# Routing steps taken three in a row in the half steps of a scan: a language-model tower on one Trainium2 core

## The chip, the cores and the metric

The kernel runs on one core of a Trainium2 chip. The metric is the device time of one execution in microseconds (us). Three runs of the kernel before gave 928.35, 929.38 and 933.91 us; the median, 929.38 us, is the time before. A further execution, with the profiler on, is the one that every row below comes from.

## The reference

Tokens (32 rows of 128, 4096 in all) go through three stages. Cut to what matters:

```python
# level: running count of brackets, clipped to 0..31, one of 32 embedding rows
h = level_emb[levels] * 0.15
# selective scan over the 128 tokens of a row; 256 channels x 16 states
for t in tokens:
    s = exp(A * dt[t]) * s + dt[t] * B[t] * x[t]
    y[t] = sum(s * C[t])
h = h + layernorm((y + D * x) * silu(z) @ w_out.T + b_out + residual) * gamma + beta
# mixture of experts: 8 experts, the 2 best of each token, each expert with CAP places
logits = layernorm(h) @ router_w.T
top_v, top_i = top_k(softmax(logits), 2)
for k in range(2):
    pos = (number of earlier tokens that chose top_i[:, k])
    keep = pos < CAP
    out += gate * keep * expert(top_i[:, k], layernorm(h))     # 256 -> 1024 -> gelu -> 256
h = h + out
```

The routing of a token is what the change is about: which two experts (the choice), and which row of each expert's region the token is sent to (its place, which needs the running count over all tokens ahead of it).

## The kernel before, in words

The 4096 tokens are cut into 8 chunks of 512. The 256 x 16 states lie on 128 partitions in 32 parts; two parts make a group, so a chunk has 16 groups (PG). Every engine runs its own program, and all of them go through the same list of passes: `chunks(body)` calls `body(c, ...)` for c = 0 to 10. This text calls it pass c. A pass has 32 half steps q, and group g of chunk c belongs to the half steps 2g and 2g + 1. Nothing is reordered at run time, so where a call stands in `body` fixes its place in that engine's queue.

For each group:

- TensorE (PE) expands the decay arguments and the C values (`expand_ac`, L1650 and L1651) and the inputs (`expand_b`, L1689 and L1690) from tables into PSUM. It stands one to two groups ahead of the scan. For the inputs there are two banks.
- ScalarE (ACT) takes exp of the decay arguments (`decay_a`, L863) and copies the C values (`copy_ca`, L874).
- VectorE (DVE) runs the scan over 512 columns (`scan`, L1221), in even half steps.
- GpSimd (POOL) multiplies the scan's results by the C values, the even tokens (`mul_even`, L718) and the odd ones (`mul_odd`, L742). For groups 4, 9 and 14 of a chunk VectorE does the even ones (L1227, half steps 9, 19 and 29), and POOL waits for it ahead of its L742.
- TensorE sums over the states, two groups at a time (`sum_states`, L1708).

A chunk's end comes in later passes. In pass c, VectorE works on chunk c-1 in `end_op`: statistics of the projection (L1247, half steps 12 to 15), `aggregate` and gamma (L1254 and L1275, 16 and 17), variance (L1258, 16), h (L1289, 23 and 24), statistics of h (L1247, 25 and 26), `aggregate` and variance again (27), and, in the next pass, the reciprocal and bias of the second norm (L1302, L1305, half steps 0 and 1). For each variance ScalarE has a square root, L902 and L905; these need another activation table than exp, so a table load of the square root and one of exp stand around each. L905 stands at ScalarE's half step 31, behind the exp and the copy of group 15 and ahead of the exp of the next chunk's group 0. TensorE's `expand_c` (L1660) for the next chunk waits for that exp, and the sum (L1708) and the inputs of group 0 (L1689) stand behind it. VectorE also makes the low halves of expert weights (`weight_lo`, L1243, half steps 3, 9, 15, 21 and 27 from pass 1 on), and the gating product `gate_z` (L1236, 7 and 23).

The routing of chunk cp is done by VectorE in pass cp + 2. It is written out as small steps, one step for each half of a half step: `routing(c - 2, q + GROUPS, 0)` is called behind the scan, and `routing(c - 2, q + GROUPS, 1)` at the end of the half step. `choose` has 13 steps (0 to 12; lines L1317 to L1355), and begins at half step 17 (S_CHOOSE is 49, counted from the pass before). `place` has 12 steps (0 to 11; L1363 to L1395), and begins at half step 25 (S_PLACE is 57). So the choice takes half steps 17 to 23, and the places take half steps 25 to 30. Nearly every step begins with `after()`, a wait for the last VectorE instruction that was counted. Most operations are on 32 to 128 numbers a partition.

Other engines are tied to the routing in three places. TensorE makes the logits (L1746) at its group 7 and the counts (L1754, L1755) at its group 11; the counts wait for step 9 of `choose`, and step 0 of `place` waits for the counts. POOL sends the rows of chunk cp to DRAM (`send`, L748) in pass cp + 3, one at each odd group, and waits for step 11 of `place` ahead of the first.

Pass 8 has no scan: it ends chunk 7's first half and routes chunk 6, and the first tiles of the experts are worked on between its half steps (`between`). In pass 9 chunk 7 is routed, at half steps 17 to 30 with nothing else between, and `final_list` follows. Then come the remaining tiles (`tile_steps`), in which TensorE's products L1789 to L1815 are nearly without a gap.

Of the kernel before, what the change touches and what calls it, by code (L numbers as in the profile page):

```python
# [60 lines left out]
def program(nc, x_tok, level_emb, w_inT, b_in, w_dtT, b_dt, a_log, w_BT, b_B, w_CT, b_C, d_skip,  # L61
# [5 lines left out]
    with ctx:  # L67
# [299 lines left out]
        def logit_bank(cp):  # L367
            return item_bank("L", cp, 0)[:, 0:TILES * NE].rearrange("p (j e) -> p j e", e=NE)

        def count_bank(cp):  # L370
            return item_bank("N", cp, 0)[:, 0:2 * P].rearrange("p (k f) -> p k f", k=2)[:, :, 0:TILES * 2 * NE]
# [76 lines left out]
        S_CHOOSE, S_PLACE = 2 * (L_STEP - PG) + 3, 2 * (N_STEP - PG) + 3  # L448
# [553 lines left out]
        def _(dve):  # L1002
# [3 lines left out]
            def done(ins):  # L1006
                ins.then_inc(vstep, 1)
                n[0] += 1

            def after():  # L1010
                dve.wait_ge(vstep, n[0])
# [301 lines left out]
            def first_max(src, k, i):  # L1313

                m = top[:, k, :]
                if i == 0:
                    done(v.tensor_reduce(m, src, AX.X, ALU.max))  # L1317
                elif i == 1:
                    done(v.tensor_tensor(eq[:, :, :], src, m.unsqueeze(2).to_broadcast([P, TILES, NE]), ALU.is_ge))
                elif i == 2:  # L1320
                    done(v.tensor_tensor_scan(cs[:, :], segmask[:, :], eq[:, :, :].rearrange("p j e -> p (j e)"), 0.0,
                                              ALU.mult, ALU.add))
                else:
                    return v.scalar_tensor_tensor(hot[:, :, k, :], cs[:, :].rearrange("p (j e) -> p j e", e=NE), 1.0,
                                                  eq[:, :, :], ALU.is_equal, ALU.mult)

            def choose(cp, i):
                if i == 0:
                    dve.wait_ge(b_ready, b_at["L", cp, 0] + 1)
                    v.tensor_copy(lg[:, :, :], logit_bank(cp)).then_inc(logit_taken, 1)  # L1330
                    return
                if i == 1:
                    dve.wait_ge(logit_taken, cp + 1)
                after()
                if i < 4:
                    first_max(lg[:, :, :], 0, i - 1)
                elif i == 4:
                    done(first_max(lg[:, :, :], 0, 3))
                elif i == 5:
                    done(v.scalar_tensor_tensor(lg2[:, :, :], hot[:, :, 0, :], -1.0e30, lg[:, :, :], ALU.mult, ALU.add))  # L1340
                elif i < 9:
                    first_max(lg2[:, :, :], 1, i - 6)
                elif i == 9:
                    first_max(lg2[:, :, :], 1, 3).then_inc(hot_ready, 1)
                elif i == 10:

                    dve.wait_ge(hot_ready, cp + 1)
                    done(v.tensor_tensor(top[:, 2, :], top[:, 0, :], top[:, 1, :], ALU.subtract))
                    done(v.tensor_tensor(dif[:, :, :], hot[:, :, 0, :], hot[:, :, 1, :], ALU.subtract))
                elif i == 11:  # L1350
                    done(v.tensor_tensor(payload[cp % 2][:, :, HID:HID + NE], dif[:, :, :],
                                         top[:, 2, :].unsqueeze(2).to_broadcast([P, TILES, NE]), ALU.mult))
                    done(v.tensor_scalar(tok_f[:, :], tok_f[:, :], float(CHUNK), None, ALU.add))
                else:
                    done(v.tensor_copy(payload[cp % 2][:, :, XW - 1:XW].bitcast(i32), tok_f[:, :].unsqueeze(2)))  # L1355

            CHOOSE_STEPS, PLACE_STEPS = 13, 12

            def place(cp, i):
                flat = "p j k e -> p j (k e)"  # L1360
                if i == 0:
                    dve.wait_ge(b_ready, b_at["N", cp, 0] + 1)
                    v.tensor_copy(counts[:, :, :], count_bank(cp)).then_inc(cnt_taken, 1)  # L1363
                    return
                if i == 1:
                    dve.wait_ge(cnt_taken, cp + 1)
                after()
                if i < 5:
                    done(v.tensor_tensor(seen[:, i, :], counts[:, 1, (i - 1) * 2 * NE:i * 2 * NE], seen[:, i - 1, :],
                                         ALU.add))  # L1370
                elif i == 5:

                    done(v.tensor_tensor(pos[:, :, :, :].rearrange(flat),
                                         counts[:, 0, :].rearrange("p (j f) -> p j f", j=TILES), seen[:, 0:TILES, :], ALU.add))
                elif i == 6:
                    done(v.tensor_copy(seen[:, 0, :], seen[:, TILES, :]))
                    done(v.tensor_scalar(kept[:, :, :, :].rearrange(flat), pos[:, :, :, :].rearrange(flat), float(CAP),
                                         None, ALU.min))
                    done(v.tensor_tensor(mul2[:, :, :, :].rearrange(flat), hot[:, :, :, :].rearrange(flat),
                                         pos[:, :, :, :].rearrange(flat), ALU.mult))  # L1380
                elif i == 7:
                    done(v.tensor_tensor(slot[:, :, :], kept[:, :, 0, :], kept[:, :, 1, :], ALU.add))
                    done(v.tensor_reduce(red2[:, :, :], mul2[:, :, :, :], AX.X, ALU.add))
                elif i == 8:
                    done(v.tensor_tensor(slot[:, :, :], slot[:, :, :],
                                         row_base[:, :].unsqueeze(1).to_broadcast([P, TILES, NE]), ALU.add))
                    done(v.tensor_scalar(drop[:, :, :], red2[:, :, :], float(CAP), DROP, ALU.is_gt, ALU.mult))
                elif i == 9:
                    for k in range(2):
                        done(v.tensor_tensor(mul1[:, :, k, :], hot[:, :, k, :], slot[:, :, :], ALU.mult))  # L1390
                elif i == 10:
                    done(v.tensor_reduce(red1[:, :, :], mul1[:, :, :, :], AX.X, ALU.add))
                else:

                    v.tensor_tensor(slot_i[cp % 2][:, :, :], red1[:, :, :], drop[:, :, :], ALU.add).then_inc(route_done, 1)  # L1395
                    dve.wait_ge(route_done, cp + 1)

            def routing(cp, q, odd):

                i = 2 * (q - S_CHOOSE) + odd  # L1400
                if 0 <= i < CHOOSE_STEPS:
                    choose(cp, i)
                i = 2 * (q - S_PLACE) + odd
                if 0 <= i < PLACE_STEPS:
                    place(cp, i)

            def early_list(i):

# [141 lines left out]
            def body(c, main, prev, prev2):  # L1550
                for q in range(GROUPS):
# [8 lines left out]
                    if prev:  # L1560
                        routing(c - 1, q, 0)
                    if prev2:
                        routing(c - 2, q + GROUPS, 0)
# [12 lines left out]
                    if prev:  # L1576
                        if q == S_GATE[1]:
                            gate_z(c - 1, 1)
                        end_op(c - 1, q)
                        routing(c - 1, q, 1)  # L1580
# [343 lines left out]
```

## Time and profile before

| | |
|---|---|
| median of three runs | 929.38 us |
| profiled execution | 927.28 us |
| its span, first to last instruction | 925.5 us |
| mean granted TensorE clock | 0.831 of full |
| VectorE busy | 589.0 us (64%) |
| TensorE busy | 704.2 us (76%) |
| POOL busy | 497.9 us (54%) |
| ScalarE busy | 472.1 us (51%) |

The first 505 us or so are tables and scan (passes 0 to 7), then come about 100 us of passes 8 and 9 and about 320 us of expert tiles. Busy time of VectorE counts an instruction from its start to its end, also where it stands still for another engine in between. Rows of a timeline are: start in us, duration in us, engine, line, operation, output and inputs, how many were merged into the row, and in brackets how long the engine sat idle before it and who released it.

### The profile page before, as it was taken

The page shows a single profiled execution, that of the slowest core. Times are in us where ns is not written, and L with a number is a line of the kernel's source. Part 1 is how long each engine was busy: PE and PEld are TensorE (multiplying, and loading weights), DVE is VectorE, ACT ScalarE, POOL GpSimd, SP SyncE. Part 2 cuts the span into 40 slices and gives each one's busy share as a digit, 9 for nine tenths or more (in the row PEclk, how much of TensorE's full clock was granted, in tenths as well). Part 3 has the DMA queues.
Part 4 walks back from the last instruction along what each step waited for, and adds up shares of the span by engine and source line. Part 5 has one row for each costly group of instructions (what it writes and reads, how often), then busy time and mean ns, then how long its engine had stood idle before and what let it go on. Part 6 is the DMA issues. An engine that isn't in the chain of part 4 may idle for free.

```text
span 925.5 us, 17820 instructions
## 1 busy us (share of the span) xinstructions
PE 704.2 (76%) x5348; PEld 454.6 (49%) x5349; DVE 589.0 (64%) x1148; ACT 472.1 (51%) x791; POOL 497.9 (54%) x426
## 2 busy tenths in 40 slices
PE   2144568686877768586693677889999999999992
PEld 1011123231322324133241555768888888888882
DVE  6897878778697896979888164565543333333330
ACT  3243346654546564554742628357755555555550
POOL 3376678865878879698777205352222223322222
PEclk8555669786867877787777799989999999999997
DMA  6999801101121121211201204345633332333222
GB/s 209 272 267 272 211 12 47 46 12 46 42 74 42 36 76 47 64 42 35 63 15 39 78 23 114 89 126 143 160 66 59 48 48 46 51 49 50 46 23 23
DMA packets 63984, 74.30 MB, mean 80 GB/s; under 512 B 5895, under 2 KB 57646, under 8 KB 63664
## 3 DMA queue, kind: packets, MB, share of 16 engines
q1 hardware_dynamic: 51632, 57.90, 22.7%
q0 software_dynamic: 12288, 15.58, 10.1%
q8 instruction: 36, 0.59, 0.3%
q14 instruction: 28, 0.23, 0.1%
HBM read 31.44 MB, written 43.52 MB: 81 GB/s over the span
## 4 chain that ended last, share of the span: by engine, by line
PE 57%; DVE 21%; ACT 8%; issue 8%; DMA 2%; POOL 1%; SPq 1%; POOLq 0%; ACTq 0%; DVEq 0%
PE bank L1789 6%; PE bank L1791 6%; PE ybank L1708 6%; PE bank L1790 6%; DVE weights L1221 6%; PE pre L1721 4%; PE pre L1814 3%; PE pre L1813 3%; PE pre L1815 3%; PE ybank L1813 3%; PE ybank L1814 3%; PE ybank L1815 3%; PE bank L1650 2%; ACT arena L863 2%; PE bank L1689 1%
## 5 line engine op out<-in xcount | busy, mean ns | idle before, releaser
L764 POOL DMA_INDIRECT out<-arena x64 | 102.7, 1605 | 227.3 <-DVE arena L1520 205.6
L742 POOL TENSOR_TENSOR weights<-weights,arena 128x512 f32<-128x512 f32 x128 | 182.7, 1429 | 45.3 <-DVE weights L1227 27.5
L1789 PE MATMUL bank<-arena,weights 128*128 128x256 f16 x512 | 142.2, 278 | 15.0 <-issue 7.4
L934 ACT ACTIVATE arena<-bank 128x512 f32<-128x512 f32 x128 | 76.4, 597 | 133.2 <-PE bank L1791 128.2
L1501 DVE SCALAR_TENSOR_TENSOR arena<-arena 128x512 f16<-128x512 f32 x128 | 87.5, 691 | 85.5 <-ACT arena L938 85.3
L1790 PE MATMUL bank<-arena,weights 128*128 128x256 f16 x512 | 141.4, 276 | 0.0
L1791 PE MATMUL bank<-arena,weights 128*128 128x256 f16 x512 | 141.2, 276 | 0.0
L863 ACT ACTIVATE arena<-bank 128x504 f32<-128x504 f32 x100 | 59.4, 594 | 104.5 <-PE bank L1650 101.4
L1221 DVE TENSOR_TENSOR_SCAN weights<-arena,bank 128x512 f32<-128x512 f32 x58 | 70.2, 1211 | 57.4 <-issue 31.6
L1650 PE MATMUL bank<-arena 64*128 64x256 f16 x256 | 59.6, 321 | 52.7 <-ACT arena L863 15.4
L718 POOL TENSOR_TENSOR weights<-weights,arena 128x504 f32<-128x504 f32 x55 | 70.8, 1286 | 51.0 <-DVE weights L1221 49.3
L1708 PE MATMUL ybank<-weights,sel 128*32 128x512 f32 x512 | 98.2, 852 | 0.0
L938 ACT ACTIVATE arena<-arena 128x512 f16<-128x512 f32 x128 | 80.6, 630 | 5.0
L1813 PE MATMUL ybank<-weights,arena 128*128 x256 | 70.5, 275 | 0.0
L1815 PE MATMUL ybank<-weights,arena 128*128 x256 | 70.4, 275 | 0.0
L1814 PE MATMUL ybank<-weights,arena 128*128 x256 | 70.3, 275 | 0.0
L1813 PE MATMUL pre<-weights,arena 128*128 x256 | 69.8, 273 | 0.0
L1814 PE MATMUL pre<-weights,arena 128*128 x256 | 69.8, 273 | 0.0
L1815 PE MATMUL pre<-weights,arena 128*128 x256 | 69.8, 273 | 0.0
L1689 PE MATMUL misc<-arena 96*128 96x256 f16 x128 | 39.9, 328 | 32.2 <-DVE weights L1221 32.1
L718 POOL TENSOR_TENSOR weights<-weights 128x504 f32<-128x504 f32 x49 | 57.6, 1176 | 10.3 <-DVE weights L1221 9.9
L1789 PEld LDWEIGHTS bank<-arena,weights 128*128 x512 | 50.3, 98 | 24.3 <-issue 16.8
(284 smaller groups left out, 1598.5 us busy)
## 6 DMA issues: line engine op xcount, KB each, us to landing
dispatch_rows<-weights SPq DMA_DIRECT2D x18, 1192.5 KB, 18.1
arena<-in_w SPq DMA_DIRECT2D x64, 256.0 KB, 2.9
arena<-dispatch_rows SPq DMA_DIRECT2D x33, 265.0 KB, 2.9
out<-rows SPq DMA_DIRECT2D x8, 512.0 KB, 3.2
weights<-in_a_log SPq DMA_DIRECT2D x1, 2048.0 KB, 11.7
weights<-level_scratch SPq DMA_DIRECT2D x1, 1024.0 KB, 5.5
out<-arena POOLq DMA_INDIRECT x64, 3.8
weights<-in_w_inT SPq DMA_DIRECT2D x2, 256.0 KB, 3.0
```

What stands on the lines that cost most here:

```text
L718: g.tensor_tensor(segs(even_part(n_))[:, :, 1:], segs(odd_part(n_))[:, :, 0:SEQ // 2 - 1], segs(caslot(n_))[:, :, 1:], ALU.mult).then_inc( ...
L742: g.tensor_tensor(pair, pair, c_sb[c % 2].unsqueeze(1).to_broadcast([P, 2, PAIRS]), ALU.mult).then_inc(odd_p, 1)
L764: g.indirect_dma_start(out=out, out_offset=bass.IndirectOffsetOnAxis(tok_i[s][:, k:k + 1], 0), in_=y_sb[s][:, k, :], in_offset=None, compu ...
L1221: v.tensor_tensor_scan(odd_part(n_), aslot(n_), item_bank("B", n_, 0)[:, :], 0.0, ALU.mult, ALU.add).then_inc(scan_done, 1)
L1501: v.scalar_tensor_tensor(h_lo[s][:, 2 * b:2 * b + 2, :], g_sb[b].rearrange(pair, j=2), H_UP, h_hi[s][:, 2 * b:2 * b + 2, :], ALU.mult, ALU ...
L1708: last = mm(ybank[32 * m:32 * m + 32, :], sel[:, blk, :], both_parts(g0 + m // 2, m % 2), start=False, stop=(blk == 3))
L1789: mm(o, wh, x_T[s][:, 0, c, :], start=(c == 0), stop=False)
L1790: mm(o, wh, x_T[s][:, 1, c, :], start=False, stop=False)
L1791: last = mm(o, wl, x_T[s][:, 0, c, :], start=False, stop=(c == 1))
L1813: mm(o, hh, wh, start=(j == 0), stop=False)
L1814: mm(o, hh, wl, start=False, stop=False)
L1815: last = mm(o, hl, wh, start=False, stop=(j == 7))
```

## The change

Each call of `routing` now takes three steps in place of one, with k = 0, 1, 2. The starting half steps S_CHOOSE and S_PLACE stay, and so does everything else. `choose` now takes 5 calls: steps 0 to 5 at half step 17, steps 6 to 11 at 18, and step 12 at 19. `place` takes 4 calls: steps 0 to 5 at half step 25, and 6 to 11 at 26. No instruction is added or taken away, and the order of the routing's instructions among themselves is the same.

```diff
             def routing(cp, q, odd):
 
-                i = 2 * (q - S_CHOOSE) + odd
-                if 0 <= i < CHOOSE_STEPS:
-                    choose(cp, i)
-                i = 2 * (q - S_PLACE) + odd
-                if 0 <= i < PLACE_STEPS:
-                    place(cp, i)
+                for k in range(3):
+                    i = 6 * (q - S_CHOOSE) + 3 * odd + k
+                    if 0 <= i < CHOOSE_STEPS:
+                        choose(cp, i)
+                    i = 6 * (q - S_PLACE) + 3 * odd + k
+                    if 0 <= i < PLACE_STEPS:
+                        place(cp, i)
```

## Rows read from the trace of the kernel before

**Rows 1.** The page: busy time of each engine, and the chain that ended last.
```profile
PE 704.2 (76%) x5348; PEld 454.6 (49%) x5349; DVE 589.0 (64%) x1148; ACT 472.1 (51%) x791; POOL 497.9 (54%) x426
...
PE 57%; DVE 21%; ACT 8%; issue 8%; DMA 2%; POOL 1%; SPq 1%; POOLq 0%; ACTq 0%; DVEq 0%
```

**Rows 2.** Stretches: busy us of PE, PEld, DVE, ACT, POOL, clock, DMA: pass 4, tiles.
```profile
284.00:340.00 56.00, 40.88 (x256) 16.22 (x255) 46.79 (x91) 30.70 (x53) 45.67 (x38) 0.77 0.17 53
...
603.00:925.00 322.00, 302.81 (x2856) 269.88 (x2856) 126.30 (x260) 175.83 (x294) 96.83 (x62) 0.97 0.36 67
```

**Rows 3.** The chain that ended last, in order of time, in pass 4.
```profile
324.38 1.14 DVE weights L1221
325.57 0.40 PE misc L1689
...
334.12 0.20 ACT nrm L905
...
336.68 1.86 PE ybank L1708 x8
338.54 0.33 PE bank L1689
```

**Rows 4.** Timeline of VectorE in pass 4.
```profile
308.52 1.20 DVE L1221 TENSOR_TENSOR_SCAN weights<-arena,bank 128x512 f32<-128x512 f32 x1
...
313.13 1.21 DVE L1319 TENSOR_TENSOR eq<-lg,top 128x32 f32<-128x32 f32 x1
...
317.74 1.42 DVE L1324 SCALAR_TENSOR_TENSOR hot<-cs,eq 128x32 bf16<-128x32 f32 x1
...
324.31 1.20 DVE L1221 TENSOR_TENSOR_SCAN weights<-arena,misc 128x512 f32<-128x512 f32 x1
...
331.65 0.77 DVE L1258 TENSOR_SCALAR nrm<-mv 128x4 f32<-128x4 f32 x1
...
333.66 0.18 DVE L1377 TENSOR_SCALAR kept<-pos 128x64 f32<-128x64 f32 x1
333.76 0.21 DVE L1379 TENSOR_TENSOR mul<-hot,pos 128x64 f32<-128x64 bf16 x1
334.01 0.19 DVE L1382 TENSOR_TENSOR slot<-kept 128x32 f32<-128x32 f32 x1
...
336.70 1.05 DVE L1395 TENSOR_TENSOR slot_i<-red,drop 128x8 int32<-128x8 f32 x1
339.71 1.22 DVE L1221 TENSOR_TENSOR_SCAN weights<-arena,bank 128x512 f32<-128x512 f32 x1 [1.96 <-PE bank L1690]
```

**Rows 5.** Timeline of POOL in pass 4.
```profile
313.02 1.27 POOL L742 TENSOR_TENSOR weights<-weights,arena 128x512 f32<-128x512 f32 x1
315.56 1.26 POOL L742 TENSOR_TENSOR weights<-weights,arena 128x512 f32<-128x512 f32 x1 [1.27 <-DVE weights L1227]
316.98 1.00 POOL L748 DMA_INDIRECT dispatch_rows<-weights,slot_i  x1 [0.15 <-issue]
318.00 1.10 POOL L718 TENSOR_TENSOR weights<-weights 128x504 f32<-128x504 f32 x1
```

**Rows 6.** The second square root and its variance: first and last of six passes.
```profile
217.47 0.77 DVE L1258 TENSOR_SCALAR nrm<-mv 128x4 f32<-128x4 f32 x1
220.48 0.20 ACT L905 ACTIVATE nrm<-nrm 128x4 f32<-128x4 f32 x1
498.92 0.69 DVE L1258 TENSOR_SCALAR nrm<-mv 128x4 f32<-128x4 f32 x1
501.67 0.20 ACT L905 ACTIVATE nrm<-nrm 128x4 f32<-128x4 f32 x1
```

**Rows 7.** The same pair in pass 8, and TensorE behind it.
```profile
555.78 0.17 DVE L1258 TENSOR_SCALAR nrm<-mv 128x4 f32<-128x4 f32 x1
555.98 0.21 ACT L905 ACTIVATE nrm<-nrm 128x4 f32<-128x4 f32 x1 [11.60 <-DVE nrm L1258]
558.24 0.28 PE L1789 MATMUL bank<-arena,weights 128*128 128x256 f16 x1 [4.91 <-ACT arena L934]
```

## The prediction

> **What bounds the kernel now.** I read the page first. TensorE is busy for 76% of the span and carries 57% of the chain that ended last, VectorE 21% [rows 1]. But the share is an average over stages. The windows show that the tiles are TensorE's alone (302.8 of 322 us at a clock of 0.97), while in pass 4 no engine is full: VectorE is busy for 46.8 of 56 us and POOL for 45.7 [rows 2]. Since routing is all VectorE's, the question is which part of a scan pass waits for VectorE. The chain in order of time answers it [rows 3]. From the half steps with gamma to the scan of group 12 (324.4) it is VectorE's own queue. Behind that scan it moves to TensorE (the inputs of group 13, then a sum), then to ScalarE, where the square root L905 runs at 334.12; then come the exp for the next chunk's group 0, a sum that takes 1.86 us, and the inputs of group 0. VectorE has by then run dry: the scan of that group begins at 339.71 after 1.96 us without work [rows 4]. From there to the next group 6 the chain is ScalarE's and TensorE's, and VectorE's routing has no say.
>
> So a pass of the scan has one gate for everything VectorE does in its routing half: when L905 can run. L905 needs the variance L1258 and ScalarE free. In pass 4 the variance is ready at 331.65 + 0.77 = 332.42 and the root starts at 334.12, so VectorE has 1.7 us to spare. In the six passes with routing and scan (2 to 7) this slack is between 1.7 and 2.2 us; in the first it is 220.48 - 218.24 = 2.24, in the last 2.06 [rows 6].
>
> The second thing to see is in VectorE's rows. The same little operation takes 0.19 us in one place and 1.21 or 1.42 in another [rows 4]. Each long one ends 0.05 us behind an instruction of POOL: L1319 ends at 314.34, POOL's L742 at 314.29; L1324 ends at 319.16, POOL's L718 at 319.10 [rows 4, 5]. So an operation that reads two tensors from SBUF, or a plain float copy or scalar operation from SBUF, stands still while a POOL multiplication is under way. Reductions, statistics, scans from PSUM and POOL's sends show no such thing. In pass 4, ahead of the second variance, seven places lose 5.8 us in all this way: two are 1.21 - 0.19 and 1.42 - 0.19, and the smallest is 0.4.
>
> The Trainium skill says of this (GPSIMD Engine Reference, Key points) that GpSimd shares its SBUF interfaces with VectorE and contends with two-input and 2-port instructions. The trace agrees, with the 1.02 and 1.23 us above, and it adds that the VectorE instruction waits for the whole of POOL's.
>
> **The change part by part.** Nothing is added or removed, so the cost is in place alone.
>
> *Moved ahead of the variance.* Steps 5 to 11 of the places stood behind the second variance (half step 27) and now stand ahead of it. They are 12 operations. One that starts without a wait follows its forerunner by 0.10 us, one that waits for it by 0.25 (333.66, 333.76, 334.01) [rows 4]. Five are exposed and seven are not: 5 x 0.25 + 7 x 0.10 = 1.95 us later for L1258.
>
> *Waits laid bare.* Before, a scan, a statistic or a gamma operation stood between most steps and hid the wait. Now about seven more of the steps that already stood ahead of the variance follow their forerunner directly (five in the choice, two in the places): 7 x 0.15 = 1.05 us.
>
> The Trainium skill says otherwise (VectorE: DVE Perf Modes, The DRAIN you can't avoid): the pipeline flush comes in any case, and a semaphore after each operation costs nothing extra. By that rule this 1.05 us would be nothing and each pass about 1 us shorter than I say. The trace speaks against it for these small operations, 0.25 against 0.10 us, and I go by the trace.
>
> *Blocked by POOL.* This needs a walk, since POOL's work is set free by the scans. I take pass 4, prices as above, a blocked operation ending 0.05 us behind POOL's instruction, POOL's multiplications 1.1 and 1.27 us with 0.13 between them, a send 1.0.
> Steps 1 and 2 of the choice run at once; the gamma pair follows to 312.5. Steps 3 and 4 meet POOL's two multiplications for group 8 and the second waits to 314.35. Scan 9 starts at 314.5, 2.5 later than before. Now POOL has nothing: its L742 for group 9 waits for VectorE's L1227 (as it does at 315.56 [rows 5]), which stands behind steps 6 to 12. So these seven steps, which cost 1.23 + 0.7 + 1.1 us of blocking before, run free in 1.95 us. Scan 10 starts at 318.2, scan 11 at 320.1 (a weight operation is blocked a little). Nothing of the choice is left behind them, so scan 12 starts at 322.8, 1.5 us earlier than its 324.31.
> Then it turns. Scans 10, 11 and 12 came close together, so POOL has a backlog (2.4 us a group, 1.15 for each send) until 329.0, all through the first call of the places. Steps 1 to 5 then fall into its gaps, and four of them are blocked for 0.5 to 1.0 us. Scan 13 starts at 329.0 (328.05 before). Steps 7 and 8 meet the two multiplications of group 13: about 1 us each. Then two statistics, steps 9 to 11, the weight operation, aggregate, and the variance is ready at 335.65. Blocking ahead of it is about 6.0 us, 0.2 more than the 5.8 of before. Check: 1.95 + 1.05 + 0.2 = 3.2 = 335.65 - 332.42.
> The cover is the slack of 1.7 us, so L905 moves from 334.12 to 335.65: plus 1.5 us, handed on in full, since the exp, the sum and the inputs behind it stand in one line. What is late next is VectorE's scan of group 0, which will sit idle some 4.5 us instead of 1.96. ScalarE and TensorE would have been ready 1.5 us earlier than before (scan 12), and this gain is not taken up.
>
> *The other passes.* The same walk in pass 5, where POOL is at another point when the gamma pair runs, gives a variance 2.0 us later against 1.74 of slack: plus 0.3. In pass 2 POOL has no sends and less backlog: plus 2.3 against 2.24, nothing. I take pass 3 like pass 5, and 6 like 4. In pass 7 the end is POOL's (the products of groups 14 and 15 and a send ahead of the first loads); L1227 of group 14 comes about 1.85 us behind the variance instead of 2.8, so plus 1.5. Sum: 0 + 0.3 + 1.5 + 0.3 + 1.5 + 1.5 = 5.1 us.
>
> *Pass 8.* No scan, no POOL multiplication. But L905 waits there directly for the variance (11.60 us idle, released by L1258), and TensorE for the gelu behind it (4.91) [rows 7]. There is no slack, and the moved steps cost 1.95, less 0.25 for waits already bare there: plus 1.7. Pass 9 and the tiles don't change.
>
> *Elsewhere.* The choice is ready for TensorE's counts earlier, but they are not waited for, so nothing. The rows' sends come a pass later: nothing. No DMA moves.
>
> Sum: 5.1 + 1.7 = 6.8 us. The profiled execution took 927.28 (span 925.5 and 1.8 around it), so 934.1; it lies 2.1 below the median of the runs, and on that footing the forecast is 929.4 + 6.8, some **936 us**.
>
> The unknown is how often a small operation falls into POOL's instruction. At the one end the places run freely too: the variance comes some 2 us earlier than L905 needs it and L905 follows scan 12, minus 2 us a pass. At the other each of the second call's steps meets a multiplication as well: plus 3 us a pass. I take the walk's value, between the two, because the blocked share of before (seven places) is nearest to it.
>
> **The rivals.**
> 1. *The small operations run in POOL's shadow.* POOL can multiply only what is scanned, so a long row of routing starves it and then runs free. For it: steps 6 to 9 of the places stand free at 333.66 to 334.53 while POOL waits [rows 4]. Against it: POOL's backlog from scans 10 to 12. It decides if the blocking ahead of the variance falls under some 2.5 us. Then -2 x 6 + 2 = -10: 919 us, faster than before.
> 2. *The slack swallows it.* If the waits laid bare cost nothing, or blocking falls by 1 us, L1258 comes within its 1.7 to 2.2 us and only pass 8 pays: 930 us, no change. For it: in two of three passes walked the miss is 0.3 or less. The skill's rule on the flush would give this.
> 3. *POOL in step with the row.* Each gap of POOL lets one or two operations through, then 1.2 us pass. Two more blocks than walked: plus 3 a pass, 929.4 + 18 + 2 = 949 us.
>
> **How the numbers follow.** Forecast 0.47; rival 1 0.17; rival 2 0.18; rival 3 0.18. The range goes from 918 (rival 1) to 948 (near rival 3). A change of 1% (9.3 us) is about what a measurement tells from none. Faster than 920.1: rival 1, 0.16. Slower than 938.7: rival 3 and a third of my forecast's own spread, 0.34. Within: 0.50.
>
> **What would show it.** Right: scan 12 some 1.5 us earlier against scan 8 than before, with L1319 to L1355 of steps 6 to 12 all at 0.16 to 0.35 us; L1369, L1382 and L1385 now at 1 us or more in places; L905 waiting for L1258 in the passes 3 to 7; the idle time ahead of the scan of group 0 at 3 to 5 us. Wrong: if L905 still stands 1 us or more behind L1258, the gate isn't the variance; if POOL's multiplications get longer (VectorE holding them) by more than VectorE gains, the price sits with POOL; if the time between scans 6 and 8 changes, something is coupled that I hold apart.

## The result, and the profile of the changed kernel

| | before | changed |
|---|---|---|
| median of six runs each | 927.70 us | 947.92 us |
| lowest and highest | 926.58, 933.91 | 942.74, 952.30 |
| profiled execution's span | 925.5 us | 944.7 us |
| mean granted TensorE clock | 0.831 | 0.846 |

The changed kernel is slower: the ratio is 1.0209, with a 95% interval of 1.0181 to 1.0236. That is 20 us, where 7 were forecast. The time lies just inside the range.

The page of the changed kernel, its busy times and its chain by engine, answers to [rows 1]:

```profile
PE 715.2 (76%) x5348; PEld 459.2 (49%) x5349; DVE 594.6 (63%) x1148; ACT 472.4 (50%) x791; POOL 495.8 (52%) x426
...
PE 56%; DVE 25%; ACT 7%; issue 7%; DMA 2%; POOL 1%; SPq 0%; POOLq 0%; ACTq 0%; DVEq 0%
```

VectorE's share of the chain has risen from 21% to 25%, while its instructions are the same in number and its busy time is only 5.6 us longer. TensorE is busy for 11 us more with the same 5348 matmuls: it ran more of them at the lower clock. The mean clock over the span doesn't show this, since it counts the first 147 us too, in which TensorE is busy for less than half the time: up to group 8 of pass 1 it was 0.63 before and 0.79 now, in the same time (147.5 and 146.6 us). Both point to where to look.

Pass 4 on VectorE in the changed kernel (a timeline, cut; it answers to [rows 4]; the scans are those of groups 8, 12, 13, 14 and the next chunk's 0):

```profile
310.17 1.20 DVE L1221 TENSOR_TENSOR_SCAN weights<-arena,bank 128x512 f32<-128x512 f32 x1
...
317.86 0.19 DVE L1324 SCALAR_TENSOR_TENSOR hot<-cs,eq 128x32 bf16<-128x32 f32 x1
...
318.76 0.17 DVE L1355 CAST payload<-tok_f 128x4 int32<-128x4 f32 x1
...
323.97 1.20 DVE L1221 TENSOR_TENSOR_SCAN weights<-arena,misc 128x512 f32<-128x512 f32 x1
...
326.17 1.43 DVE L1369 TENSOR_TENSOR seen<-counts,seen 128x16 f32<-128x16 f32 x2
...
328.29 1.57 DVE L1369 TENSOR_TENSOR seen<-counts,seen 128x16 f32<-128x16 f32 x2
329.90 1.21 DVE L1373 TENSOR_TENSOR pos<-counts,seen 128x64 f32<-128x64 f32 x1
331.03 1.21 DVE L1221 TENSOR_TENSOR_SCAN weights<-arena,misc 128x512 f32<-128x512 f32 x1
...
332.57 0.96 DVE L1382 TENSOR_TENSOR slot<-kept 128x32 f32<-128x32 f32 x1
...
333.69 1.24 DVE L1385 TENSOR_TENSOR slot<-slot,row_base 128x32 f32<-128x32 f32 x1
...
337.56 0.17 DVE L1258 TENSOR_SCALAR nrm<-mv 128x4 f32<-128x4 f32 x1
337.67 1.22 DVE L1221 TENSOR_TENSOR_SCAN weights<-arena,bank 128x512 f32<-128x512 f32 x1
...
343.24 1.22 DVE L1221 TENSOR_TENSOR_SCAN weights<-arena,bank 128x512 f32<-128x512 f32 x1 [2.51 <-issue]
```

The reader sees both halves of the forecast's picture. The row of the choice runs free: L1324, which took 1.42 us in [rows 4], takes 0.19, and the scan of group 12 comes 13.8 us behind that of group 8 instead of 15.8. The row of the places is caught: five rows with blocked operations take 1 to 1.6 us, and the variance is ready at 27.56 us behind the scan of group 8 instead of 23.90. POOL's timeline shows both causes, the pause in the choice (the bracket) and the backlog behind it (no bracket, so no idle time):

```profile
319.66 1.27 POOL L742 TENSOR_TENSOR weights<-weights,arena 128x512 f32<-128x512 f32 x1 [4.96 <-DVE weights L1227]
...
326.09 1.27 POOL L742 TENSOR_TENSOR weights<-weights,arena 128x512 f32<-128x512 f32 x1
...
328.53 1.09 POOL L718 TENSOR_TENSOR weights<-weights,arena 128x504 f32<-128x504 f32 x1
329.76 1.27 POOL L742 TENSOR_TENSOR weights<-weights,arena 128x512 f32<-128x512 f32 x1
```

L1373 ends at 331.11, POOL's L742 at 331.03. ScalarE now waits in every pass. Its timeline in passes 4 and 8, and the view of waits with us in total, times and longest:

```profile
337.76 0.20 ACT L905 ACTIVATE nrm<-nrm 128x4 f32<-128x4 f32 x1 [4.34 <-DVE nrm L1258]
...
574.17 0.20 ACT L905 ACTIVATE nrm<-nrm 128x4 f32<-128x4 f32 x1 [13.67 <-DVE nrm L1258]
```
```profile
ACT nrm L905 <- DVE nrm L1258: 32.7, 8, 13.7
```

Before, L905 waited twice for 12.3 us in all, nearly all of it the 11.60 of pass 8 [rows 7].

**Where the 19.2 us of the two spans lie.** From the scan of group 8 to L905, and from L905 to the next chunk's group 8, in us:

```
pass                    2      3      4      5      6      7
g8 to L905, before    25.55  25.66  25.60  25.67  25.74  24.82
g8 to L905, changed   24.99  27.93  27.59  27.59  27.93  25.44
L905 to g8, before    32.74  29.64  31.49  29.61  30.22
L905 to g8, changed   29.71  32.72  31.71  29.62  31.52
```

The first two lines differ by 8.4 us in sum; from L905 of pass 7 to POOL's send that the first tile waits for there are 1.05 us more; from the end of the projection of pass 8 to its L905, 2.07 more (14.39 and 16.46). That is 11.5 us along the path that was forecast. The rest, 7.7 us, is in stretches that hold the same work: 1.65 in the second pair of lines (passes 1 to 6), -0.2 before it, 0.9 from the send to the projection of pass 8, 4.3 in that projection, and 1.0 behind L905 of pass 8. TensorE's timeline shows the largest, first of the kernel before, then of the changed one:

```profile
536.25 0.66 PE L1738 MATMUL bank<-ident,rows 128*128 128x128 f32 x4 [3.02 <-ACT weights L891]
...
537.91 1.13 PE L1721 MATMUL pre<-wo,arena 128*128 128x256 f32 x4
```
```profile
548.10 1.12 PE L1739 MATMUL bank<-ident,rows 128*128 128x128 f32 x4 [3.02 <-ACT weights L891]
...
551.17 2.07 PE L1722 MATMUL pre<-wo,arena 128*128 128x256 f32 x4
```

These are the same four matmuls, the second of four such groups (the changed kernel is one line longer, so L1721 is L1722 there). The windows show a clock of 1.00 around them before, and of 0.56 after:

```profile
534.00:542.00 8.00, 5.75 (x27) 3.74 (x27) 2.15 (x4) 4.08 (x5) 0.00 (x0) 1.00 0.00 0
```
```profile
546.00:556.00 10.00, 7.90 (x20) 4.74 (x21) 1.99 (x3) 3.93 (x5) 0.00 (x0) 0.56 0.00 0
```

So each of these groups of matmuls ran at TensorE's upper level, 2.4 GHz, before and at the lower, 1.2 GHz, after. In both kernels a gap of 3.02 us stood ahead of them.

### The profile page after: what moved, and what is told of

It is laid out like the page before. It is cut to its first block, busy times and chain, and to the rows that moved or that the text cites. A ratio compares the mean times of both kernels' runs of the same rounds, so it can differ in the third digit from the quotient of the medians.

```text
span 944.7 us, 17820 instructions
## 1 busy us (share of the span) xinstructions
PE 715.2 (76%) x5348; PEld 459.2 (49%) x5349; DVE 594.6 (63%) x1148; ACT 472.4 (50%) x791; POOL 495.8 (52%) x426
## 4 chain that ended last, share of the span: by engine, by line
PE 56%; DVE 25%; ACT 7%; issue 7%; DMA 2%; POOL 1%; SPq 0%; POOLq 0%; ACTq 0%; DVEq 0%
PE bank L1790 6%; PE bank L1791 6%; PE bank L1792 6%; DVE weights L1221 6%; PE ybank L1709 5%; PE pre L1722 4%; PE pre L1816 3%; PE pre L1814 3%; PE pre L1815 3%; PE ybank L1814 3%; PE ybank L1815 3%; PE ybank L1816 3%; PE bank L1651 2%; ACT arena L863 2%; DVE seen L1369 2%
## 5 line engine op out<-in xcount | busy, mean ns | idle before, releaser
L742 POOL TENSOR_TENSOR weights<-weights,arena 128x512 f32<-128x512 f32 x128 | 179.0, 1400 | 71.3 <-DVE weights L1227 55.8
L1651 PE MATMUL bank<-arena 64*128 64x256 f16 x256 | 61.2, 328 | 44.4 <-ACT arena L863 15.5
L718 POOL TENSOR_TENSOR weights<-weights,arena 128x504 f32<-128x504 f32 x55 | 71.3, 1296 | 36.5 <-DVE weights L1221 34.5
L718 POOL TENSOR_TENSOR weights<-weights 128x504 f32<-128x504 f32 x49 | 58.3, 1190 | 10.8 <-DVE weights L1221 10.5
L1652 PE MATMUL bank<-arena 64*128 64x256 f16 x256 | 62.0, 329 | 0.0
```

Of the source, the lines that this page charges most:

```text
L718: g.tensor_tensor(segs(even_part(n_))[:, :, 1:], segs(odd_part(n_))[:, :, 0:SEQ // 2 - 1], segs(caslot(n_))[:, :, 1:], ALU.mult).then_inc( ...
L742: g.tensor_tensor(pair, pair, c_sb[c % 2].unsqueeze(1).to_broadcast([P, 2, PAIRS]), ALU.mult).then_inc(odd_p, 1)
```

## The experiments

All are compared with runs of the kernel before on the same chip. "Routing half" is the stretch from the scan of group 8 to L905, as above.

**Choice alone in a row.**

```diff
-                i = 2 * (q - S_CHOOSE) + odd
-                if 0 <= i < CHOOSE_STEPS:
-                    choose(cp, i)
+                for i in range(6 * (q - S_CHOOSE) + 3 * odd, 6 * (q - S_CHOOSE) + 3 * odd + 3):
+                    if 0 <= i < CHOOSE_STEPS:
+                        choose(cp, i)
```

> Only the choice three in a row, the places as before. Gate theory (the second variance L1258 gates the square root L905; in the choice's row VectorE's small operations run free because POOL waits for L1227): the scan of group 12 comes 1.2 to 2.2 us earlier against that of group 8 in each of six passes, the places keep their spacing, and L905 follows: 918 to 924 us. Rival (any row delays the scans, and the chunk pays for it): 932 to 940 us. Steps 6 to 12 of the choice cost 0.16 to 0.35 us each.

Measured: 927.14 us against 928.02, ratio 0.9986 (0.9962 to 1.0010). The mechanism came as expected: group 12 stands 13.80 us behind group 8, and L905 comes at 23.73 in pass 4, 1.9 us earlier; it waits for the variance by a little:

```profile
331.39 0.21 ACT L905 ACTIVATE nrm<-nrm 128x4 f32<-128x4 f32 x1 [0.47 <-DVE nrm L1258]
```

The time missed the 918 to 924 that was expected. In the profiled execution the routing halves of passes 2 to 7 are 10.8 us shorter, but the other halves of passes 1 to 6 are 5.3 us longer and the stretch from L905 of pass 7 to that of pass 8 6.6 us longer, with the lower clock in the projection (four groups of 1.9 to 2.1 us). The gain was there, and it was given back in stretches where TensorE's clock was lower: over them TensorE was busy for 193.1 us instead of 182.0, with the same matmuls. This profile is of the slowest of the ten runs (930.49 us), so the split is that of one execution, and the median says only that gain and loss about cancel. The run also kills the rival: a row as such doesn't make the routing half longer.

**Places alone in a row.**

```diff
-                i = 2 * (q - S_PLACE) + odd
-                if 0 <= i < PLACE_STEPS:
-                    place(cp, i)
+                for i in range(6 * (q - S_PLACE) + 3 * odd, 6 * (q - S_PLACE) + 3 * odd + 3):
+                    if 0 <= i < PLACE_STEPS:
+                        place(cp, i)
```

> Only the places three in a row, the choice as before. Gate theory: the variance comes 3 to 4 us later against the scan of group 12, the slack of 1.7 to 2.2 us swallows part: 1.5 to 2.5 us a pass in six passes and 2 us in pass 8, so 938 to 945 us (up to 4 us more if TensorE's granted clock falls in pass 8). Rival (the choice's row is what costs, by the later scans 9 and 10): within 3 us of the kernel before, 926 to 931 us.

Measured: 937.20 us, ratio 1.0116 (1.0052 to 1.0181), 9 us, a little under the expectation. In pass 4 the variance is ready 26.71 us behind group 8 (23.90 before), L905 waits for it:

```profile
334.18 0.20 ACT L905 ACTIVATE nrm<-nrm 128x4 f32<-128x4 f32 x1 [1.21 <-DVE nrm L1258]
```

The routing half is 26.74 us, 1.1 more than before: 2.8 less the slack of 1.7. Behind a spread choice the step from the scan of group 12 to that of 13 is 4.2 us, with both in a row it is 7.1, and before it was 3.7. So the two rows together cost more than the sum: choice alone -1, places alone +9, both +20. What the choice's row adds between groups 12 and 13 is POOL's backlog. Behind the spread choice POOL sat idle ahead of group 13, and the two pairs of L1369 took 0.42 and 0.71 us where they took 1.43 and 1.57 in the changed kernel, L1373 0.22 in place of 1.21:

```profile
328.73 1.16 POOL L718 TENSOR_TENSOR weights<-weights,arena 128x504 f32<-128x504 f32 x1 [1.71 <-DVE weights L1221]
```

These three differences make the whole of the 2.85 us between 4.21 and 7.06.

**Places behind the variance, in a row.** Step 0 stays where it was (TensorE's inputs of group 14 wait for it), steps 1 to 11 begin at half step 28 (cut to what is new for the places; the choice is in a row as in the change).

```diff
+                if (q, odd) == (S_PLACE, 0):
+                    place(cp, 0)
+                i = 6 * (q - S_PLACE - 3) + 3 * odd + 1
+                for k in range(i, i + 3):
+                    if 1 <= k < PLACE_STEPS:
+                        place(cp, k)
```

> Choice and places three in a row, but steps 1 to 11 of the places moved behind the second variance (from half step 28). Gate theory: L1258 comes 1.5 to 2 us after where ScalarE could take it or earlier, L905 follows the scan of group 12: 910 to 922 us, and L905 waits for nothing. Rival 1 (rows cost by themselves, wherever they stand, through bare waits and late scans): above 935 us. Rival 2 (VectorE becomes late for the scan of the next group 0): 925 to 932 us, with no idle time ahead of that scan.

Measured: 925.04 us, ratio 0.9964 (0.9931 to 0.9997). Same instructions, same rows of three, and 23 us less than the changed kernel. In pass 4 the variance is ready at 21.51 us and L905 comes at 24.71, without a wait:

```profile
323.18 0.76 DVE L1258 TENSOR_SCALAR nrm<-mv 128x4 f32<-128x4 f32 x1
```
```profile
325.85 1.28 ACT L905 ACT_TABLE_LOAD   x1
327.14 0.20 ACT L905 ACTIVATE nrm<-nrm 128x4 f32<-128x4 f32 x1
```

Where the steps stand against the variance is what decides. The time is 3 us above the expected range, again with the projection of pass 8 at the lower clock. It is also where rival 2 has its range, and a part of that is there: ahead of the scan of the next group 0 VectorE now sits idle for 0.77 us in pass 4 (2.51 in the changed kernel) and not at all in passes 3 and 5, where that scan comes 0.2 to 0.3 us later behind L905.

**Pass 8 alone.** The three in a row only for `cp == NCHUNK - 2` (cut; the lines in brackets stand for loops shown before).

```diff
+                if cp == NCHUNK - 2:
+                    ...  (three steps each, as in the change)
+                else:
+                    ...  (one step each, as before)
```

> Three in a row in pass 8 only. Gate theory: only L905 of pass 8 moves, by 2 us: 929 to 931 us. Rival (pass 8 by itself lost 8 us in the changed kernel, by its own order of work): 934 to 937 us. If TensorE's clock in the projection of pass 8 stays at 1.00, the 4 us there belong to where the earlier passes end, not to the order in pass 8.

Measured: 932.08 us against 928.02, ratio 1.0055 (1.0028 to 1.0083), 1 us above the expected 929 to 931. In the profile the stretch from L905 of pass 7 to that of pass 8 took 56.2 us (54.3 before, 62.6 in the changed kernel), and the projection ran at 1.13 us a group. So the order in pass 8 costs about 2 us, and the other 6 of that stretch don't come from pass 8's own order. Behind L905 of pass 8 this profile has 1.4 us more than before (370.9 and 369.5), so the 1.0 us there in the changed kernel may belong to pass 8's order too; no run settles it.

**Is it POOL?** Both L718 and L742 cut to 8 columns (the rest of the products isn't computed), and the rows of the even parts cleared at the start in full, once with the routing spread, once three in a row. The results of these two are wrong by what isn't computed. Of the diff only L742 is shown.

```diff
-                g.tensor_tensor(pair, pair, c_sb[c % 2].unsqueeze(1).to_broadcast([P, 2, PAIRS]), ALU.mult)
+                g.tensor_tensor(pair[:, :, 0:8], pair[:, :, 0:8], c_sb[c % 2][:, 0:8].unsqueeze(1).to_broadcast([P, 2, 8]), ALU.mult)
```

> POOL's multiplications L718 and L742 cut to 8 columns each (one column of each of the 8 rows, and the first 8 of each half), routing spread as before; the results of the left-out columns aren't computed. Partner of the next run. Contention theory: no operation of the routing takes over 0.4 us any more, and VectorE's busy time falls by 5 us or more a pass. The time itself is no verdict (POOL's own work is gone, 900 to 920 us).

> The same cut of POOL's multiplications with the routing three in a row. Contention theory: the difference to the run with the routing spread falls from 20 us to what the moved steps, the bare waits and pass 8 cost, less slack: 2 to 8 us, and the step from scan 12 to scan 13 from 7.1 us to below 4.5. Rival (the row costs by its place in VectorE's queue alone): the difference stays at 14 to 20 us.

Measured: 828.65 us spread and 835.01 in a row, a difference of 6.4 us in place of 20. (Both are far under the expected 900. The larger part of that isn't POOL's time: with other numbers in the routing fewer expert tiles were worked on, 4724 matmuls in both instead of 5348, and behind L905 of pass 8 the span is 306.2 us in place of 369.5. So these two are compared with each other alone.) No operation is blocked: L1369 takes 169 ns in the mean (351 in the kernel before), and the step from group 12 to 13 with the rows is 3.85 us instead of 7.1. VectorE in pass 4 of the spread one (the scan of group 13, the variance), then of the one in a row:

```profile
307.28 1.22 DVE L1222 TENSOR_TENSOR_SCAN weights<-arena,misc 128x512 f32<-128x512 f32 x1
310.64 0.17 DVE L1259 TENSOR_SCALAR nrm<-mv 128x4 f32<-128x4 f32 x1
```
```profile
302.66 1.21 DVE L1222 TENSOR_TENSOR_SCAN weights<-arena,misc 128x512 f32<-128x512 f32 x1
307.37 0.17 DVE L1259 TENSOR_SCALAR nrm<-mv 128x4 f32<-128x4 f32 x1
```

These are 3.4 and 4.7 us from the scan's start to the variance's. So behind group 12 the moved steps and bare waits are there without POOL, at 1.35 us behind group 13 and 0.78 between 12 and 13, 2.13 in sum, and 2.13 or 2.14 in each of passes 2 to 6. With POOL's work the changed kernel's step from 12 to 13 alone is 3.3 us longer than before.

**A shift of everything.** Ten chained memsets on VectorE ahead of the first scan, first in the kernel before, then in the changed one. They ask whether the lower clock hangs on the place in time.

```diff
             dve.wait_ge(ld_g, 48)
+            for _ in range(10):
+                link(v.memset(dif[:, :, :], 0.0))
```

> The kernel before with 10 small memsets in a chain on VectorE (about 2 us) ahead of the first scan. Clock theory (where a gap of TensorE falls decides its clock, and a shift of everything alone changes the time by some us): the time moves by something else than 2 us, between -3 and +8, and stretches of the same work differ in granted clock. Rival (the clock is a property of the order of work): 2 us more and the same clock in each stretch.

> The changed kernel with the 10 small memsets (2.2 us) ahead of the first scan. If TensorE's clock hangs on what went before it and not on the time of day (as the delay in the kernel before showed), the profile is that of the changed kernel moved by 2.2 us: four groups of matmuls of the projection in pass 8 at 1.9 to 2.1 us again, 948 to 952 us. Rival (luck of one execution): the projection runs at the full clock, 1.0 to 1.1 us a group, and the time is 944 to 946 us.

Measured: 929.07 us against 927.68, ratio 1.0016 (0.9983 to 1.0049), and 949.52 us against 928.90, ratio 1.0232 (1.0188 to 1.0276), the same as without the memsets. As a shift the edit did little. The memsets took 1.5 us and the first scan began 1.0 us later, but by group 8 of pass 1 that was gone (147.41 us, 147.48 before). The 2.2 us by which the span with the memsets is longer in the kernel before came after it in pass 1, 1.65 of them from L905 to the next group 8, at a clock of 0.73 where before had 0.80; from pass 2 on both ran in step. In the changed kernel neither picture held: the routing halves are those of the changed kernel, and the others differ by up to 3.4 us for the same work. So the next question was how much one execution differs from another with no edit at all.

**The two kernels again, unchanged.** One more run each of the changed kernel and of the kernel before, so one value each and no interval.

> The changed kernel once more, nothing edited, to see what another execution does. If TensorE's clock is a chance of the execution: the routing halves stay at 27.6 to 27.9 us, while the stretches from L905 to the next group 8 and the projection of pass 8 (1.9 to 2.1 us a group) differ from the first profile by some us. Rival (the clock follows from the order of work): the same clock in each stretch and 62 to 63 us from L905 of pass 7 to that of pass 8.

> The kernel before once more, nothing edited. If the clock is a chance of the execution: the projection of pass 8 may run at 1.9 us a group here too, and the span moves by up to 8 us (the runs of the kernel before lie between 924 and 934 us). Rival: the same clock in each stretch as in the first profile, 54.3 us from L905 of pass 7 to that of pass 8, span 925 to 926 us.

Measured: 949.17 and 927.51 us, with 928.58 for the kernel before beside them; spans 947.4 and 925.8. The routing halves repeat: 153.8 us in sum over passes 2 to 7 (153.0 in the first profile of before), and 160.8 (161.5) in the changed kernel. The stretches of TensorE work between them don't. From L905 to the next group 8 in pass 2, windows of the kernel before, then of its second execution:

```profile
220.50:253.20 32.70, 26.80 (x145) 10.31 (x145) 21.18 (x26) 17.49 (x32) 26.06 (x21) 0.74 0.09 29
```
```profile
220.80:250.70 29.90, 23.75 (x144) 9.37 (x144) 21.41 (x28) 17.38 (x33) 25.12 (x20) 0.83 0.10 32
```

And the same stretch of the changed kernel, then of its second execution:

```profile
219.80:249.50 29.70, 23.57 (x143) 9.43 (x143) 21.12 (x23) 17.30 (x32) 25.02 (x20) 0.83 0.13 41
```
```profile
221.30:254.40 33.10, 27.29 (x145) 10.57 (x145) 22.09 (x23) 17.48 (x32) 25.73 (x21) 0.73 0.12 37
```

Two levels for the same code at the same time in the program, in both kernels. The projection of pass 8 shows it too; this is its first and third group in the kernel before, executed again; in its first profile all four were at the upper level (the row of 1.13 us above):

```profile
533.90 1.05 PE L1721 MATMUL pre<-wo,arena 128*128 128x256 f32 x4
...
537.53 2.07 PE L1721 MATMUL pre<-wo,arena 128*128 128x256 f32 x4
```

The rival that a kernel's clock is fixed stretch by stretch fell, and with it the reading of a single stretch: the full 4.3 us of the projection are no fixed property of the change. In the changed kernel executed again, and in the one with memsets, only the first of the four groups took 1.91 us and the other three 1.13. Something of it does go with the order, though: that first group ran at the lower level in all six profiles with the choice in a row and POOL's full work, and at the upper in all six with the choice spread. Pass 1 shows how much is chance alone. It has no routing, and its stretch from group 8 to L905 took 15.9 us at a clock of 0.97 in the kernel before, 17.2 at 0.87 in its second execution, and 19.1 at 0.73 in three other profiles, two of them with the choice spread.

What is left is the sum. The stretches outside the routing halves, from L905 to the next group 8 in passes 1 to 6 and from L905 of pass 7 to that of pass 8, come to:

```
choice spread                      choice in a row
before                239.5        changed                        249.5
before again          238.5        changed again                  253.0
before, memsets       241.0        changed, memsets               251.2
three in pass 8 only  239.0        choice alone                   251.5
places alone          242.0        places behind the variance     251.6
places late           238.4        places late                    243.3
```

In the four that place three in a row ahead of the variance (the three changed and places alone) some 3 us of this are the routing of pass 7's end and of pass 8, and about 2 in the run with pass 8 alone. In `places late` behind the row of the choice, another 1.0 is the scan of group 0, which comes 0.5 us later behind L905 in two passes. The rest is TensorE, ScalarE and POOL with the same instructions. Every execution with the choice in a row has a higher sum than every one with it spread, by 1.3 us at the least (243.3 against 242.0) and 14.6 at the most. The clock and TensorE's busy time say the same: over these stretches the mean granted clock was 0.795 to 0.814 with the choice spread and 0.752 to 0.788 with it in a row, and TensorE was busy for 179.8 to 184.6 us and for 187.0 to 195.2 us. These are one to three profiles of each kernel. In the pair with the narrow multiplications the sums are 237.0 spread and 239.9 in a row, of which 2.1 are the order in pass 8; so with POOL's work cut there is hardly such a loss. One stretch's clock is a chance of the execution, but less clock in all goes with the choice in a row while POOL has its full work.

**The best order found, and its control.** Choice in a row; of the places, step 0 at half step 25 and the rest one or two at a time from the second half of 27 (the diff again without the choice).

```diff
+                if (q, odd) == (S_PLACE, 0):
+                    place(cp, 0)
+                at = 2 * (q - S_PLACE - 3) + odd + 1
+                for k in {0: (1,), 1: (2,), 2: (3,), 3: (4, 5), 4: (6,), 5: (7,), 6: (8, 9), 7: (10,), 8: (11,)}.get(at, ()):
+                    place(cp, k)
```

> Choice three in a row; of the places, step 0 stays at half step 25 and the other eleven follow one or two at a time from the second half of half step 27, behind the second variance. Gate theory: the variance is early as with all of them behind it in a row, the scan of group 15 isn't pushed back (14 to 15 in 3 us instead of 6 to 7.5), so as good or better than that kernel: 918 to 926 us. Rival: the row behind the variance was no burden, 925 us again. L905 doesn't wait for L1258.

Measured: 922.11 us against 927.68, ratio 0.9927 (0.9902 to 0.9953). It beats both kernels: 5.6 us less than before, 26 less than the change. The step from group 14 to 15 is 3.8 us (6.8 with the row behind the variance), and L905 comes at 23.26 us in pass 4 without a wait. It keeps the early scan of group 12, and of the kernels with that row it has the smallest sum in the table above (one profile).

The control leaves the choice spread:

> The choice spread as before, and the places late (step 0 at half step 25, the rest from 27 on, one or two at a time). Gate theory: in the kernel before ScalarE, not the variance, is what L905 waits for (it had 1.7 to 2.2 us to spare), so an earlier variance is worth nothing: 925 to 930 us, L905 25.4 to 25.9 us behind the scan of group 8 as before, with over 2.5 us between L1258 and L905. Rival (moving places behind the variance is what brought the 5 us of the kernel with both): 919 to 923 us.

Measured: 926.13 us against 928.90, ratio 0.9959 (0.9938 to 0.9981). In pass 4 the variance is ready at 22.13 us and L905 stands where it always stood, at 25.64:

```profile
337.16 0.76 DVE L1258 TENSOR_SCALAR nrm<-mv 128x4 f32<-128x4 f32 x1
```
```profile
340.14 1.28 ACT L905 ACT_TABLE_LOAD   x1
341.43 0.20 ACT L905 ACTIVATE nrm<-nrm 128x4 f32<-128x4 f32 x1
```

1.8 us earlier are worth nothing there, as expected: with the choice spread, ScalarE and TensorE are the gate. The 3 us that it gains are traced in part: in pass 8, which has no slack, L905 waits for 10.68 us instead of 11.60, so 0.9 us are there. (Its profile, 931.55 us, is of the slowest of its eleven runs and can't give the rest.)

## Why the prediction was right in its direction and wrong in its size

- *The gate.* Right. In the profile of the changed kernel L905 waits for L1258 in every pass; with the same rows behind the variance it waits for nothing in the scan passes with routing (925.04 us), and an earlier variance alone moves nothing in the scan passes (25.64 us in pass 4). One sign of it missed: VectorE sits idle ahead of the scan of group 0 for 2.5 us, where 3 to 5 were forecast, since three of its long operations now stand behind the late variance.
- *The free row of the choice.* Right: group 12 came 2.0 us earlier in pass 4 (1.5 forecast), 1.5 in pass 5 (1.5 forecast).
- *Moved steps and bare waits, 1.95 + 1.05 us.* Right as far as it can be told. All moved steps and two of the seven bare waits stand behind the scan of group 12, which is 1.95 + 0.30 = 2.25 us; without POOL's work, in the pair with the narrow multiplications, it is 2.13. The other five waits, 0.75 us, stand ahead of that scan, where this pair differs by anything from -0.7 to +1.3 us between passes, so no run isolates them.
- *Blocking in the places' row.* This is the first of the two steps that failed, a term of the sum that was mis-sized: 0.2 us more blocking in pass 4, and the same or less in the other passes. The walk of pass 4 was near: from group 12 to 13 it had 6.2 us and 7.1 were measured, behind group 13 it had 6.65 and 6.7 were measured, and L905 moved by 2.0 us where 1.5 were forecast. The other passes were not. The variance of pass 5 came 3.63 us later (2.0 forecast), and passes 3 and 5, taken at plus 0.3 us each, measured plus 2.3 and 1.9, since the row and POOL fall into the same step in each pass: from group 12 to 13 it is 7.05 or 7.06 us in each of passes 3 to 6, and the routing half is 27.6 or 27.9 us in all of passes 3 to 6, in both executions. Pass 2 was 0.6 us shorter where no change was forecast, and pass 6 2.2 longer (1.5). Summed with the last products of pass 7, the scan passes cost 9.5 us where 5.1 were forecast. Rival 3, POOL in step with the row, is what happened, at 2 us a pass in passes 3 to 6 instead of its 3. That its 949 us lie next to the measured 948 is luck: by the routing alone it would be 11.5 us more than before, not 20.
- *Pass 8.* Near in the profile: 2.07 us (1.7 forecast). But the run with pass 8 alone is 4 us slower, with an interval from 2.6 to 7.7 that lies above the forecast; its profile has 1.4 us more behind pass 8, which weren't traced.
- *What the forecast had at nothing.* This is the other step that failed. 7.7 of the 19.2 us lie in stretches whose work didn't change, most of it at a lower TensorE clock; in the second pair of executions it is some 11 us of 21.6. The sum left this out altogether, and it is the larger part of the miss of 12.4 us: 4.4 come from the scan passes, 0.4 from pass 8, 7.7 from here. Which stretch pays is a chance of the execution; that the sum is higher shows in all three executions of this order against all three of the kernel before (249.5, 253.0 and 251.2 us against 239.5, 238.5 and 241.0, of which 3 in each of the first three are routing).

The Trainium skill's sentence on the pipeline flush (VectorE: DVE Perf Modes, The DRAIN you can't avoid) would have a wait cost nothing between two operations. The narrow pair speaks against it for operations of this size: with POOL out of the way, the same instructions with two more bare waits and seven moved steps bring the variance 2.13 us later behind group 12, where the 12 moved operations at 0.10 us each would make 1.2. The two parts weren't separated by a run; the distance of 0.25 against 0.10 us between small operations [rows 4] is what bears on the waits alone.

Left open: why the choice in a row goes with less clock; that it is the cause, these few profiles suggest and don't show. No run changed TensorE's clock by itself. The gap ahead of the projection of pass 8 doesn't tell it: it was 3.02 us in the first profile of before and 3.01 in the second, and the projection ran at the upper level in the one and, from its second group, at the lower in the other.

## What to carry to other kernels

Small VectorE operations that fill the gaps between long ones have a price that depends on POOL, so ask of each place not how long the operation is but what POOL is doing there: a row is free where POOL waits for VectorE, and is caught where it has a backlog. Before moving steps, find the one VectorE result that another engine waits for, and keep all that isn't needed for it behind it; here that alone turns 948 us into 925. Two halves of a change can cost more together than apart, so run each alone.

## What the runs showed of the hardware

- A VectorE operation with two SBUF inputs of as little as 16 numbers a partition takes up to 1.2 us when it starts during a GpSimd multiplication, and between two of these one or two such operations get through (L1369, two in 1.43 and two in 1.57 us). With the multiplications cut to 8 columns the same operation took 0.17 us.
- The same 143 to 145 matmuls of a scan half took 29.6 us at a mean granted clock of 0.83 and 31.5 at 0.80 in the kernel before, and up to 33.1 at 0.73 in the changed one, and one kernel executed twice had the same half at 0.74 once and at 0.83 once (32.7 and 29.9 us). A single stretch of a single profile can so differ by 3 us with nothing changed. Ask a stretch with unchanged work that is longer for its granted clock first, and look at a second profile of the same kernel.
- A gain of 10.8 us in the routing halves (choice alone in a row) was given back nearly whole in other stretches.
